# Projecting queries and keys two chunks per job, with the halves doubled after the matmul instead of before it

## The diff under test

A job now projects two neighbouring chunks, 128 different features, so there are 8 jobs per part, at steps 3, 5, ..., 17, and the weights are not doubled (half the size, 4 pieces instead of 8 to prepare). The lower half of a bank then holds chunk i and the upper half chunk 8 + i. ScalarE makes six copies of 64 x 256 per job: each half's queries to both partition halves of `q_two`, and its keys to their own half of `k_two`. VectorE makes four subtractions of 64 x 256 per job (before: two per job, twice as many jobs). The high keys of a group go to `keys_ones` by two DMA transfers that ScalarE issues, not by a ScalarE copy. The first job of the values moves from step 19 to step 20.

```diff
-JOBS = {1: ("xt", 0), 2: ("wo", 0), **{s: ("qk", s - 3) for s in range(3, 19)},
-        19: ("v", 0), 22: ("v", 1), 26: ("v", 2), 31: ("v", 3)}
+PAIRS = C // 2
+JOBS = {1: ("xt", 0), 2: ("wo", 0), **{3 + 2 * i: ("qk", i) for i in range(PAIRS)},
+        20: ("v", 0), 22: ("v", 1), 26: ("v", 2), 31: ("v", 3)}
...
-WEIGHT_PIECES = [(w, slice(c, c + C // 4)) for c in range(0, C, C // 4) for w in range(2)]
+WEIGHT_PIECES = [(w, slice(c, c + PAIRS // 2)) for c in range(0, PAIRS, PAIRS // 2) for w in range(2)]
...
-    qk = [sb(f"qk{s}", [P, 2, HG, C, GT], F32R) for s in range(2)]
+    q_two = [sb(f"q_two{s}", [P, HG, C, GT], F32R) for s in range(2)]
+    k_two = [sb(f"k_two{s}", [P, HG, C, GT], F32R) for s in range(2)]
...
-                    act.activation(qk[slot][:, :, :, i, :], bank.rearrange("p (w g t) -> p w g t", w=2, g=HG),
-                                   ACT.Copy).then_inc(hi_ready, 1)
+                    made = bank.rearrange("p (w g t) -> p w g t", w=2, g=HG)
+                    for h, own in enumerate(halves):
+                        for to in halves:
+                            act.activation(q_two[slot][to, :, h * PAIRS + i, :], made[own, 0], ACT.Copy)
+                        last = act.activation(k_two[slot][own, :, h * PAIRS + i, :], made[own, 1], ACT.Copy)
+                    last.then_inc(hi_ready, 1)
...
+            def high_keys(g, gl, own_part, slot):
+                s = slot if gl < HG else 1 - slot
+                act.wait_ge(qk_ready, (own_part + 1) * PAIRS)
+                wait_for(act, p_ready, (g - 1) * KB)
+                wait_for(act, keys_ones_ready, g * 32)
+                for h, own in enumerate(halves):
+                    keys = k_two[s][own, gl % HG, h * PAIRS:(h + 1) * PAIRS, :].rearrange("p c t -> p (c t)")
+                    act.dma_start(keys_ones[lower, gl % 2, h * HALF:(h + 1) * HALF].bitcast(F32), keys.bitcast(F32))\
+                        .then_inc(keys_ones_ready, 16)
...
-                act.activation(keys_ones[DH:P, gl % 2, :], qk[s][0:DH, 1, gl % HG].rearrange("p c t -> p (c t)"),
-                               ACT.Copy).then_inc(keys_ones_ready, 1)
...
-                    dve.tensor_tensor(q_lo[slot][DH:P, :, i, :], half[DH:P, 0], qk[slot][DH:P, 0, :, i, :].bitcast(F32),
-                                      ALU.subtract)
-                    k_lo = qk[slot][DH:P, 1, :, i, :]
-                    dve.tensor_tensor(k_lo, half[DH:P, 1], k_lo.bitcast(F32), ALU.subtract).then_inc(qk_ready, 1)
+                    for h, own in enumerate(halves):
+                        at = h * PAIRS + i
+                        dve.tensor_tensor(q_lo[slot][lower, :, at, :], half[own, 0], q_two[slot][own, :, at, :].bitcast(F32),
+                                          ALU.subtract)
+                        last = dve.tensor_tensor(k_two[slot][halves[1 - h], :, at, :], half[own, 1],
+                                                 k_two[slot][own, :, at, :].bitcast(F32), ALU.subtract)
+                    last.then_inc(qk_ready, 1)
```

More of the change, by code:

```diff
@@ L186, in self_attention @@
     ident = t["ident"]
-    w_raw = attn[:].rearrange("p a b -> p (a b)").rearrange("p (w c d) -> p w c d", w=2, c=C)
+    w_raw = attn[:].rearrange("p a b -> p (a b)").rearrange("p (w c d) -> p w c d", w=2, c=PAIRS)
+    lower, upper = slice(0, DH), slice(DH, P)
+    halves = (lower, upper)
     sc = psum("scores", [P, 2, POS], F32)
@@ L218, in freed @@
         if kind == "qk":
-            return qk_ready, (part + 1) * C + i + 1
+            return qk_ready, (part + 1) * PAIRS + i + 1
         if kind == "v":
@@ L229, in bank_of @@
         return pj[:, ORDER.index(job) % 2, :]
-    def twice(a):
-        return a.rearrange("p c (o d) -> p c o d", o=1).broadcast_to([P, C // 4, 2, DH])
     def weights_low(eng, pieces):
@@ L238, in weights_low @@
             eng.wait_ge(w_hi_ready, n + 1)
-            eng.tensor_tensor(w_lo[:, w, cs], twice(w_raw[:, w, cs]), w_hi[:, w, cs].bitcast(F32), ALU.subtract)\
+            eng.tensor_tensor(w_lo[:, w, cs], w_raw[:, w, cs], w_hi[:, w, cs].bitcast(F32), ALU.subtract)\
                .then_inc(w_ready if n < 2 else w_rest_ready, 1)
@@ L310, in _ @@
             for w, cs in WEIGHT_PIECES:
-                act.activation(w_hi[:, w, cs], twice(w_raw[:, w, cs]), ACT.Copy).then_inc(w_hi_ready, 1)
+                act.activation(w_hi[:, w, cs], w_raw[:, w, cs], ACT.Copy).then_inc(w_hi_ready, 1)
             def evacuate(job, slot, part):
@@ L345, in steps @@
                         evacuate(jobs[k], 1 - slot, part)
+            def high_keys(g, gl, own_part, slot):
[7 more added lines that the diff above has]
+                        .then_inc(keys_ones_ready, 16)
             def max_row(g, gl, slot):
                 act.wait_ge(max_turned, g + 1)
-                row = q_lo[slot if gl < HG else 1 - slot][0:1, gl % HG].rearrange("p c t -> p (c t)")
+                row = q_lo[slot if gl < HG else 1 - slot][DH:DH + 1, gl % HG].rearrange("p c t -> p (c t)")
                 act.activation(row, ov[0:1, (gl + 1) % 2, :], ACT.Copy).then_inc(max_rows_ready, 1)
-            def high_keys(g, gl, own_part, slot):
-                s = slot if gl < HG else 1 - slot
-                act.wait_ge(hi_ready, (own_part + 1) * C)
-                act.activation(keys_ones[DH:P, gl % 2, :], qk[s][0:DH, 1, gl % HG].rearrange("p c t -> p (c t)"),
-                               ACT.Copy).then_inc(keys_ones_ready, 1)
             def first(job):
@@ L412, in rest @@
                 elif kind == "qk":
-                    dve.wait_ge(hi_ready, (part + 1) * C + i + 1)
-                    dve.tensor_tensor(q_lo[slot][DH:P, :, i, :], half[DH:P, 0], qk[slot][DH:P, 0, :, i, :].bitcast(F32),
-                                      ALU.subtract)
-                    k_lo = qk[slot][DH:P, 1, :, i, :]
-                    dve.tensor_tensor(k_lo, half[DH:P, 1], k_lo.bitcast(F32), ALU.subtract).then_inc(qk_ready, 1)
+                    dve.wait_ge(hi_ready, (part + 1) * PAIRS + i + 1)
+                    for h, own in enumerate(halves):
[5 more added lines that the diff above has]
+                    last.then_inc(qk_ready, 1)
                 elif kind == "wo":
@@ L504, in project @@
                         pe.wait_ge(w_ready, 2)
-                    elif i % 4 == 0 and isinstance(part, int) and part < 0:
-                        pe.wait_ge(w_rest_ready, i // 2)
+                    elif i == PAIRS // 2 and isinstance(part, int) and part < 0:
+                        pe.wait_ge(w_rest_ready, 2)
                     for w in range(2):
                         out = bank[:, w * PT:(w + 1) * PT]
-                        hi = w_hi[:, w, i].rearrange("p o d -> p (o d)")
-                        lo = w_lo[:, w, i].rearrange("p o d -> p (o d)")
+                        hi, lo = w_hi[:, w, i], w_lo[:, w, i]
                         pe.matmul(out, hi, xT_hi[:], start=True, stop=False)
@@ L535, in scores @@
                 wait_for(pe, max_ready, m - 1)
-                flat = lambda w: qk[slot][:, w, g].rearrange("p c t -> p (c t)")
-                pe.matmul(sc[:, ml % 2, :], flat(0)[:, b * P:(b + 1) * P], flat(1), start=True, stop=True)\
+                flat = lambda a: a[slot][:, g].rearrange("p c t -> p (c t)")
+                pe.matmul(sc[:, ml % 2, :], flat(q_two)[:, b * P:(b + 1) * P], flat(k_two), start=True, stop=True)\
                   .then_inc(sc_full, 1)
@@ L544, in turn_maxima @@
                 for b in range(KB):
-                    last = pe.matmul(ov[0:DH, (gl + 1) % 2, b * P:(b + 1) * P],
+                    last = pe.matmul(ov[lower, (gl + 1) % 2, b * P:(b + 1) * P],
                                      neg_max[:, gl % 4, b:b + 1].broadcast_to([P, DH]), ident_r[:], start=True, stop=True)
@@ L573, in scores_t_of @@
                 s = slot if k < STEPS else 1 - slot
-                flat = lambda w: qk[s][:, w, g_of].rearrange("p c t -> p (c t)")
-                keys = flat(1)[:, b * P:(b + 1) * P]
+                flat = lambda a: a[s][:, g_of].rearrange("p c t -> p (c t)")
+                keys = flat(k_two)[:, b * P:(b + 1) * P]
                 out = st[:, k % 2, :]
                 wait_for(pe, p_ready, part * STEPS + k - 1)
-                pe.matmul(out, keys, flat(0), start=True, stop=False)
+                pe.matmul(out, keys, flat(q_two), start=True, stop=False)
                 if b == 0:
                     pe.wait_ge(max_rows_ready, part * HG + k // KB + 1)
-                    pe.wait_ge(keys_ones_ready, part * HG + k // KB + 1)
+                    pe.wait_ge(keys_ones_ready, (part * HG + k // KB + 1) * 32)
                 pe.matmul(out, keys_ones[:, k // KB % 2, b * P:(b + 1) * P],
-                          q_lo[s][:, g_of].rearrange("p c t -> p (c t)"), start=False, stop=True).then_inc(st_full, 1)
+                          flat(q_lo), start=False, stop=True).then_inc(st_full, 1)
             def steps(part, slot, has_before, has_next):
@@ L592, in steps @@
```

(15 more changed lines are left out.)

## The computation

```python
x = x + attn(_layernorm(x), wq, wk, wv, wo)      # then cross-attention, then experts
# attn: bsz 4, seqlen 512, 16 heads, head_dim 64
xq = jnp.einsum('bsh,oh->bso', x, wq).reshape(bsz, 16, seqlen, 64)
xk = jnp.einsum('bsh,oh->bso', x, wk).reshape(bsz, 16, seqlen, 64)
xv = jnp.einsum('bsh,oh->bso', x, wv).reshape(bsz, 16, seqlen, 64)
scores = softmax(jnp.einsum('bhid,bhjd->bhij', xq, xk) * 64 ** -0.5)
out = jnp.einsum('bhij,bhjd->bhid', scores, xv).reshape(bsz, seqlen, 1024)
return jnp.einsum('bso,ho->bsh', out, wo)
```

## The kernel as it stood

| | before |
|---|---|
| time, median of 3 | 919.63 us (917.85 to 922.47) |
| profiled execution | 925.08 us, span 923.3 us |
| TensorE busy | 862.1 us (93%) |
| VectorE busy | 599.8 us (65%) |
| ScalarE busy | 447.0 us (48%) |
| GpSimd busy | 365.5 us (40%) |
| TensorE's mean granted clock | 0.955 of full speed |

### Its profile

The page is one execution under the profiler, slowest core; times in us unless marked ns, Lnnn a source line. Parts: engine busy times, 40 slices in busy tenths (PEclk is TensorE's granted clock), DMA queues, the critical chain, the costliest instruction groups (busy, mean ns, idle before and its releaser), DMA issues. The chain is left out here.

```text
span 923.3 us, 16502 instructions
## 1 busy us (share of the span) xinstructions
PE 862.1 (93%) x5460; PEld 620.1 (67%) x5460; DVE 599.8 (65%) x1388; ACT 447.0 (48%) x803; POOL 365.5 (40%) x303
## 2 busy tenths in 40 slices
PE   3999999999899999899999998699999479999998
PEld 3676676676576676576676665567666368888887
DVE  4777677587477677567677585745886575555554
ACT  3765565465355555456555564335455452323222
POOL 7154444444344444444444465527676240000000
PEclk9999999999899999899999999569999669999999
DMA  4000000000000000000000100900000000000000
GB/s 140 1 2 1 2 1 1 2 1 1 3 2 1 2 1 1 3 2 1 2 1 1 41 1 13 252 1 1 1 0 1 1 0 1 12 0 11 0 11 11
DMA packets 17719, 12.17 MB, mean 13 GB/s; under 512 B 9440, under 2 KB 16864, under 8 KB 17520
## 3 DMA queue, kind: packets, MB, share of 16 engines
q1 hardware_dynamic: 17648, 11.24, 4.3%
HBM read 10.19 MB, written 1.05 MB: 12 GB/s over the span
## 5 line engine op out<-in xcount | busy, mean ns | idle before, releaser
L289 POOL TENSOR_TENSOR p_sum<-p_sum,probs 128x512 f32<-128x512 f32 x128 | 163.4, 1276 | 167.1 <-ACT probs L330 164.7
L402 DVE TENSOR_REDUCE neg_max<-scores 128x1 fp32r<-128x512 f32 x256 | 175.2, 686 | 68.9 <-PE scores L537 65.8
L330 ACT ACTIVATE probs<-scoresT 128x512 f32<-128x512 f32 x256 | 150.5, 589 | 55.0 <-PE scoresT L582 49.5
L558 PE MATMUL out_and_sum<-probs,vals_self 128*64 128x256 f32 x1024 | 140.3, 396 | 0.0
L286 POOL TENSOR_TENSOR p_sum<-probs 128x512 f32<-128x512 f32 x64 | 81.9, 1280 | 128.8 <-ACT probs L330 128.8
L319 ACT ACTIVATE qk<-projected 128x512 fp32r<-128x512 f32 x120 | 71.0, 592 | 98.9 <-PE projected L513 98.1
L578 PE MATMUL scoresT<-qk 128*128 128x512 f32 x256 | 110.9, 433 | 6.1 <-issue 6.1
L558 PEld LDWEIGHTS out_and_sum<-probs,vals_self 128*64 128x64 f32 x1024 | 62.8, 137 | 65.2 <-issue 34.6
L582 PE MATMUL scoresT<-q_lo,keys_ones 128*128 128x512 f32 x256 | 103.8, 405 | 0.7
L537 PE MATMUL scores<-qk 128*128 128x512 f32 x256 | 102.1, 400 | 2.1 <-DVE qk L417 1.5
L1213 ACT ACTIVATE gate<-g 128x512 f32<-128x512 f32 x72 | 42.9, 597 | 118.1 <-PE u L1334 118.0
(11 more groups left out here) (204 smaller groups left out, 1603.2 us busy)
## 6 DMA issues: line engine op xcount, KB each, us to landing
ctx_rep<-in_ctxT SPq DMA_DIRECT2D x4, 616.0 KB, 7.7
up<-in_up SPq DMA_DIRECT2D x2, 1024.0 KB, 6.8
x_res<-in_x SPq DMA_DIRECT2D x4, 256.0 KB, 3.5
down<-in_down SPq DMA_DIRECT2D x1, 1024.0 KB, 8.9
out<-x_res SPq DMA_DIRECT2D x4, 256.0 KB, 2.3
attn<-in_wqT SPq DMA_DIRECT2D x1, 512.0 KB, 4.9
attn<-in_wkT SPq DMA_DIRECT2D x1, 512.0 KB, 6.9
wvT<-in_wvT SPq DMA_DIRECT2D x1, 512.0 KB, 7.0
```

Source lines behind the costliest of these rows:

```text
L289: pool.tensor_tensor(total, total, probs[:, ml % PB, :], ALU.add)\
L330: act.activation(probs[:, ml % PB, :], st[:, ml % 2, :], ACT.Exp, scale=DH ** -0.5).then_inc(p_ready, 1)
L402: dve.tensor_reduce(neg_max[:, ml // KB % 4, ml % KB:ml % KB + 1], sc[:, ml % 2, :], AX.X, ALU.max, negate=True).then_inc(max_ready, 1)
L558: pe.matmul(ov[DH * odd:DH * odd + DH, gl % 2, 0:HALF], vals[:, gl, b, :], probs[:, (gl * KB + b) % PB, HALF * odd:HALF * odd + HALF], sta ...
```

## A guess before measuring

The prediction took TensorE to bound the projecting steps, with new waits behind ScalarE's copies. Jobs saved, row waits, delayed maxima and start summed as 919.6 - 39 + 50 + 8 + 1 = 940 us, range 924 to 958.

## On the chip

Run time went up by 6.5%.

The changed kernel takes 980.72 us (median of 4, 977.07 to 982.72) against 920.88 for the kernel before on the same chip: a ratio of 1.0649, 95% interval 1.0601 to 1.0698. It is slower, as forecast, but by 60 us and not by 20, and outside the range of 924 to 958.

What follows compares the result with a forecast made beforehand.

Steps and rivals of the forecast that it cites:

- 0.70 us off for each of 56 jobs, 39 us: Projecting steps on TensorE: 8 jobs fewer in each of 7 parts, 39 us saved, all from the path.
- a wait for the row at 28 steps, 50 us: Second scoresT matmul on TensorE waits 1.8 us for ScalarE's row of maxima, four steps per part: 50 us added.
- VectorE's maxima: Four later subtractions on VectorE push its maxima back by 0.3 us per four steps: 8 us added.
- The high keys by DMA transfer: Keys moved by DMA have a whole group's time and should not show; no time added.
- one copy was sized at 0.30 us: ScalarE's 256-column copies before the row of maxima: about 0.30 us each, 1.8 us for six.
- 1.8 for the row: Row done 2.7 us after the job, TensorE arriving after 0.9 us: a 1.8 us wait.
- the start was put at +1 us: Kernel start: gains 2 us on weights, loses about 3 us on ScalarE's copies; 1 us added.
- the row was taken for the path: Projecting steps: TensorE held by ScalarE's row of maxima, 50 us; VectorE's later maxima add another 8 us.

## Review

### Why the prediction had the sign right and the size wrong

**The main cause.** In the changed kernel ScalarE copies a projecting job's bank in six pieces that take 2.24 us. In program order the row of maxima stands behind them on ScalarE, and on VectorE the next maximum stands behind four subtractions that need the copies; TensorE waits for both. With the row moved ahead of the copies and the subtractions behind the next maximum, and every operation kept, the kernel took 909.7 us against 980.7, a ratio of 0.987 to the kernel before. So the loss comes from what was queued behind the copies, not from the amount of work. The Trainium skill (PSUM — Partial Sum Buffer, "Engine vs sequencer instructions") says that the queues of ScalarE and VectorE are strict FIFO. The trace agrees: scores begun at 131.24 got their maximum at 135.48, though VectorE had nothing to do until 133.21.

**What was right.** The prediction took 0.70 us off for each of 56 jobs, 39 us, and set against it a wait for the row at 28 steps, 50 us. The trace puts 49.7 us of waits on that row, and 8.7 us on VectorE's maxima, for which the prediction had 8. That the 50 fits so well is in part luck: the copies last longer than it said, and in many rounds TensorE comes later too, because it has just waited for a maximum. Not all of the 39 us is shown: with both queues reordered and all the work kept, the kernel is 13 us faster than the kernel before. The high keys by DMA transfer were said not to show: with ScalarE copies in their place the kernel took 979.3 us, the same.

**First step that failed: one copy was sized at 0.30 us.** It was worked out from a 512-column copy and the one behind it, 0.49 us apart, less the difference of lengths. Six copies would be 1.8 us; they take 2.24 (130.97 to 133.21). The overlap seen in that one pair was taken for every copy, and most of the six do not overlap. The second scoresT comes 2.23 us late in the round shown (133.93 against 131.70), and 1.6 to 1.9 in the later rounds of a part, in which TensorE has lost time to a maximum already. Put together, four steps at full clock take 9.77 us, 2.45 more than the 7.32 that would be left of 8.72 without two jobs of 0.70; the prediction's 1.8 for the row and 0.3 for the maxima make 2.1, and 28 x 0.35 is 10 us.

**Second, and the largest: TensorE's clock was left out of the sum.** In the first full part the granted clock was 0.95 of full speed, 1.00 before. In the second, behind waits of 2.06 and 1.69 us, it was 0.56 from 143.5 to 147.0 us, close to the lower of its levels (1.2 and 2.4 GHz), and eight matmuls with the values took 1.98 us there instead of 1.08. With the waits filled by repeated matmuls the clock went back to 1.00 and the time to 964.3 us: the clock cost about 16 us.

**Third: the start was put at +1 us.** It is 6.1 us longer. ScalarE's copies for the first eight jobs begin 1.3 us earlier (16.72 against 18.03) but take 17.9 us instead of 12.9, so they lose 5 us and not 3. TensorE's granted clock up to the end of the start is 0.83, against 1.00 before; that it accounts for the rest is not shown.

These three make 940 + 10 + 16 + 5 = 971; about 10 us of the 980.7 are not assigned. The traces cannot settle them: the two profiled executions took 925.1 and 977.1 us, 52 apart and not 60. In them self-attention's last product with the values ends at 567.6 and 622.8 us (the 530 us given with the profile before are too low), so self-attention holds the whole difference.

**Fourth, in the picture and not in the sum: the row was taken for the path.** VectorE's maxima were priced as an extra 0.3 us per four steps, on top of the row. They end a second path as long as the first. With the row alone moved ahead of the copies, the four steps took the same 9.77 us, 54.3 us of waits for maxima replaced 49.7 us for the row, and the kernel took 969.2 us. Whoever had followed the prediction and moved the row would have gained 12 us of the 71 that both reorderings together gave.

**The dose.** With the two copies per job that double the queries left out (and that product with them), the copies took 1.33 us, the wait 1.16 instead of 2.06, and the kernel 937.5 us: 43 us less, of which 0.9 us of wait in each of 28 rounds make 25. The rest is put down to the clock, which was 1.00 in its first full part, and to a start 1.2 us shorter; no run isolates these. With both queues reordered the same two copies brought 9 us.

### What to carry to other kernels

When one engine's eviction grows, list what stands behind it in program order on that engine and on every engine that waits for it, and ask which of these another engine needs soon; move those ahead before counting the work. Two such items on different engines can hide one another: the profile names the one that comes last, and mending it alone only brings out the other. And price a wait of the matmul engine above its length: here 1.7 to 2.1 us of idling per round cost 16 us more in clock.

### What the runs showed of the hardware

ScalarE's small copies overlap only in part. With four copies per job a copy starts 0.28 us after one that reads and writes the same partition half (122.37 to 122.65, 123.03 to 123.31), and 0.38 after one in the other half (122.65 to 123.03). The six copies of the changed kernel take 2.24 us, 0.37 on average: only the last starts 0.28 us behind the one before it, the others, where the half that is read or written changes, 0.39. It is so in all 64 jobs of either kernel. The Trainium skill (ScalarE: Activation LUTs, "What ACT_TABLE_LOAD costs") says that back-to-back ACTIVATEs overlap by about 93 ns; the trace agrees within a half (0.38 long, 0.28 apart) and not from one half to the other. That the change of partitions is the reason is read from these starts alone; no run isolates it.

Issuing a pair of transfers keeps ScalarE's queue for 1.12 us (134.62), longer than the two ScalarE copies that can replace them (0.42 us each in the kernel that used them); here it fell into a stretch in which ScalarE had nothing else to do, and that kernel took 979.3 us, the same.
